# Second attention's softmax: exponentials head by head from PSUM on ScalarE, with the maximum as bias and the row sums from its accumulator

## The chip, the cores and the metric

The kernel runs on one core of one Trainium2 chip. The core has a matrix engine (TensorE, PE in the profile), whose weight loads are listed apart (PEld), a vector engine (VectorE, DVE), an engine for functions and copies (ScalarE, ACT), a general one (GpSimd, POOL) and SyncE (SP), which issues DMAs. Each engine works through its own queue in order; they wait for each other by semaphores. The metric is the device time of one launch in microseconds (us), lower is better.

## The reference, cut to what matters

Two transformer layers of gated cross-attention, each followed by a mixture of experts. The change touches the attention of the second layer alone: 8 batches of 512 tokens with 512 channels attend to 120 context rows, with 16 heads of 32 channels.

```python
q = (x @ wq + bq).reshape(B, SQ, N_HEADS, D_HEAD)
k = (y @ wk + bk).reshape(B, SKV, N_HEADS, D_HEAD)
v = (y @ wv + bv).reshape(B, SKV, N_HEADS, D_HEAD)
scores = jnp.einsum('bqhd,bkhd->bhqk', q, k) / jnp.sqrt(jnp.asarray(D_HEAD, x.dtype))
attn = jax.nn.softmax(scores, axis=-1)
out = jnp.einsum('bhqk,bkhd->bqhd', attn, v).reshape(B, SQ, D_EMBED)
return out @ wo + bo
...
x = x + jnp.tanh(g_xattn[1]) * _L1_xattn_ref(_layernorm(x, axis=-1), ctx_768, ...)
```

All of it is float32.

## The kernel before

The program has five stages, one after the other: attention of layer 1, its experts, attention of layer 2 (`attention1`, the place of the change), the routing of layer 2, its experts. `attention1` lasts from about 2040 to 2547 us of the profiled execution.

Its main loop runs over *bodies* n from -2 to 9, each of eight *steps* s. Bodies 0 to 7 make the softmax of batch n; the work of the neighbouring batches is laid around it, so the bodies before 0 and after 7 only fill and drain. One step handles one block of 128 tokens (`t`, four blocks) and one half of the heads (`cp`, eight heads each). Step u = 8n + s goes like this:

- `scores` (L1912): TensorE writes 128 x 960 scores (8 heads of 120 keys) into one of two PSUM areas of two banks.
- `centre` (L2085, L2089): VectorE takes the maximum of each head and row, then writes the scores less the maximum from PSUM to `Pr` in SBUF.
- `exp` (L2008): ScalarE makes the exponential of all 960 columns in place, with the constant 1/sqrt(32) as scale.
- `total` (L2094, L2097): VectorE sums each head and takes the reciprocal.
- `share` (L1872): GpSimd multiplies `Pr` by the reciprocals.
- two steps later `turn` (L1922): TensorE transposes `Pr` in two halves of four heads, and ScalarE copies each half to `PT` (`keep_turned`, L2003).

Everything else of TensorE is a *fill*, listed by step in `FILLS1`. A fill writes one of two more PSUM banks (`mb`), strictly in turn, and the engine that empties the bank frees it for the fill after the next:

```python
FILLS1 = ((("q", 2), ("r", 1), ("nt", 3)),
          (("q", 3), ("yt", 0), ("r", 2)),
          (("pv", 2), ("yt", 1), ("pv", 3), ("yt", 2), ("r", 3)),
          (("yt", 3), ("o", 0), ("q", 0)),
          (("o", 1),),
          (("o", 2), ("nt", 0)),
          (("o", 3), ("nt", 1)),
          (("q", 1), ("pv", 0), ("pv", 1), ("r", 0), ("nt", 2)))
```

`yt` transposes the normalised tokens (L1945), `q` projects them (L1951), `pv` multiplies P and V (L1955), `o` is the output projection (L1962), `nt` transposes the result's norm (L1966) and `r` makes the router's logits (L1970). ScalarE empties yt (L2019), q (L2022), pv (L2025) and nt (L2027); VectorE empties o (`result`, the residual add, L2105) and r (`logits`, L2125). A written name such as pv3 is the fill ("pv", 3). The fills that belong to later stages of a batch appear only where their batch exists: r starts in step 7 of body 1 and is in step 2 of bodies 2 to 9.

The order within ScalarE's step is: copy of the first half of P, then the emptying of a first fill if that is pv or yt, then the exponentials, then the rest. In step 2 (`BEFORE_EXP`) the second half of P and one more fill are copied ahead of the exponentials; the copies of pv3 and yt2 come behind them. VectorE's step is: `centre`, the norms and adds that fall into the step, `total`, then the emptying of o or r.

Of the kernel before, what the change touches and what calls it, by code (L numbers as in the profile page):

```python
# [19 lines left out]
ALU = mybir.AluOpType  # L20
ACT = mybir.ActivationFunctionType
AX = mybir.AxisListType

P = 128
# [6 lines left out]
CL, CD = 120, 384  # L31
# [1664 lines left out]
HS = 8  # L1696
# [23 lines left out]
def attention1(nc, k, ins):  # L1720
    sems = Semaphores(nc)
    with ExitStack() as ctx:
# [11 lines left out]
        veps3, rstd3 = sb("veps3", [P, QT]), sb("rstd3", [P, QT])  # L1734
        xT, qT = sb("xT", [P, DC, S]), sb("qT", [P, DC, S])
        Pr = sb("Pr", [P, 3, 2, 4, CL])
        smax, ssum, rinv = sb("smax", [P, 3, HS]), sb("ssum", [P, 3, HS]), sb("rinv", [P, 3, HS])
        PT = sb("PT", [P, 2, HS, S])
        OT, N3, N3T = sb("OT", [P, DC, S]), sb("N3", [P, 2, D]), sb("N3T", [P, 2, DC, P])
        bank = k.bank  # L1740
# [13 lines left out]
        r_biased, x3_ready = sem("r_biased"), sem("x3_ready")  # L1754
        filled, emptied = [sem(f"filled{i}") for i in range(2)], [sem(f"emptied{i}") for i in range(2)]
        turned, pt_out = [sem(f"turned{i}") for i in range(2)], [sem(f"pt_out{i}") for i in range(2)]
        s_done, max_done, centred, exp_done = sem("s_done"), sem("max_done"), sem("centred"), sem("exp_done")
        sum_done, rinv_done, p_ready = sem("sum_done"), sem("rinv_done"), sem("p_ready")

        bodies = range(-2, B + 2)  # L1760

# [29 lines left out]
        with nc.Block() as block:  # L1791
# [37 lines left out]
            def _(pool):  # L1829
# [45 lines left out]

                for t in range(QT):
                    root(0, t)
                for n in bodies:
                    if n == 0:
                        pool.wait_ge(wo_in, 48)  # L1880
                        pool.tensor_scalar(bo[:, :], bo[:, :], k.gate[:, 1:2], None, ALU.mult).then_inc(folded, 1)
                        pool.wait_ge(folded, 2)
                    for s in range(STEPS1):
                        if s in NORM3_AT and 0 <= n - 1 < B:
                            root3(n - 1, NORM3_AT[s])
                        if s in ROOT1_AT and 0 < n + ROOT1_AT[s][0] < B:
                            root(n + ROOT1_AT[s][0], ROOT1_AT[s][1])
                        if s in BIAS1_AT and PLAIN <= n + BIAS1_AT[s][0] < B:
                            bias(n + BIAS1_AT[s][0], BIAS1_AT[s][1])
                        if softmax(n):  # L1890
                            if s >= QT:
                                residual(n, s - QT)
                            share(STEPS1 * n + s)

            @block.tensor
            def _(pe):
                def scores(n, s):
                    u, cp, t = STEPS1 * n + s, s // QT, s % QT
                    if s == 0:
                        pe.wait_ge(k_ready, n + 1)  # L1900
                    if t == 0:
                        for ci in range(2):
                            wait_emptied(pe, n, ("q", 2 * cp + ci))
                    if u == 0:
                        pe.wait_ge(kv_in, 48)
                    if u >= 2:
                        pe.wait_ge(centred, u - 1)
                    for ci in range(2):
                        c = 2 * cp + ci
                        for h in range(2):  # L1910
                            r = slice(64 * h, 64 * h + 64)
                            mm = nc.tensor.matmul(Sb[u % 2][:, h, 2 * ci:2 * ci + 2, :], qT[r, c, t * P:t * P + P],  # L1912
                                                  kcur[r, n % 2, c, :, :], start=True, stop=True)
                    mm.then_inc(s_done, 1)
# [72 lines left out]
            def _(act):  # L1987
# [16 lines left out]
                        .then_inc(pt_out[i], 1)  # L2004

                def exp(u):
                    act.wait_ge(centred, u + 1)
                    act.activation(Pr[:, u % 3, :, :, :], Pr[:, u % 3, :, :, :], ACT.Exp, scale=DH1 ** -0.5).then_inc(exp_done, 1)  # L2008

                def empty(n, f):  # L2010
                    kind, a = f
                    if kind in ("r", "o") or not there(n, f):
                        return
                    i = batch_of(n, f)
                    bk_, c_ = fill(i, f)
                    m = mb[bk_]
                    act.wait_ge(filled[bk_], c_)
                    if kind == "yt":
                        x = act.activation(xT[:, :, a * P:a * P + P], chunks(m), ACT.Copy)  # L2019
                    elif kind == "q":  # L2020
                        act.wait_ge(wq_in, 32)
                        x = act.activation(qT[:, a, :], m, ACT.Identity, bias=bq[:, a:a + 1])  # L2022
                    elif kind == "pv":

                        x = act.activation(OT[:, a, :], m, ACT.Identity, bias=bv[:, a:a + 1])  # L2025
                    else:
                        x = act.activation(N3T[:, a % 2, :, :], chunks(m), ACT.Copy)  # L2027
                    x.then_inc(emptied[bk_], 1)
# [26 lines left out]
            def _(dve):  # L2055
# [23 lines left out]
                    dve.tensor_scalar(Y[:, t, :], X[:, i % 4, t, :], mv[:, t, 0:1], rstd[:, t:t + 1], ALU.subtract, ALU.mult)\  # L2079
                        .then_inc(y_ready, 1)  # L2080

                def centre(u):
                    flat8 = smax[:, u % 3, :].rearrange("p (h g) -> p h g", h=2)
                    dve.wait_ge(s_done, u + 1)
                    dve.tensor_reduce(flat8, Sb[u % 2], AX.X, ALU.max).then_inc(max_done, 1)  # L2085
                    dve.wait_ge(max_done, u + 1)
                    if u >= 3:
                        dve.wait_ge(turned[1], u - 2)
                    dve.tensor_tensor(Pr[:, u % 3, :, :, :], Sb[u % 2], flat8.unsqueeze(3).to_broadcast([P, 2, 4, CL]), ALU.subtract)\  # L2089
                        .then_inc(centred, 1)  # L2090

                def total(u):
                    dve.wait_ge(exp_done, u + 1)
                    dve.tensor_reduce(ssum[:, u % 3, :].rearrange("p (h g) -> p h g", h=2), Pr[:, u % 3, :, :, :], AX.X, ALU.add)\  # L2094
                        .then_inc(sum_done, 1)
                    dve.wait_ge(sum_done, u + 1)
                    dve.reciprocal(rinv[:, u % 3, :], ssum[:, u % 3, :]).then_inc(rinv_done, 1)  # L2097

                def result(n, f):
# [32 lines left out]
                for n in bodies:  # L2132
                    for s in range(STEPS1):
                        u = STEPS1 * n + s
                        if softmax(n):
                            centre(u)
                        if s in NORM3_AT and 0 <= n - 1 < B:
                            norm3(n - 1, NORM3_AT[s])
                        if s in NORM1_AT and 0 < n + NORM1_AT[s][0] < B:
                            norm(n + NORM1_AT[s][0], NORM1_AT[s][1])  # L2140
                        if s in ADD_AT and 0 < n + ADD_AT[s][0] < B:
                            add(n + ADD_AT[s][0], ADD_AT[s][1])
                        if softmax(n):
                            total(u)
                        for f in FILLS1[s]:
                            if f[0] == "o" and there(n, f):
                                result(n, f)
                            if f[0] == "r" and there(n, f):
                                logits(n, f)
# [83 lines left out]
```

## Time and profile before

| | |
|---|---|
| median of three runs | 3915.5 us (3915.26 to 3916.49) |
| the profiled execution | 3922.73 us, span from first to last instruction 3921.0 us |
| busy in the span | PE 3700.8 us (94%), DVE 2895.4 (74%), ACT 1886.0 (48%), POOL 1091.0 (28%) |
| mean granted TensorE clock | 0.973 of full speed |

The busy time of an engine is the time in which it had an instruction at work; the share over the span is a mean over stages with different limits, so the stage of the change has to be read by itself. The granted clock of TensorE has two levels, 0.50 (1.2 GHz) and 1.00 (2.4 GHz); a value between them is a mean over a stretch.

### The profile page before, as it was taken

What the parts mean: (1) busy time and instruction counts of PE and PEld (TensorE: products, weight loads), DVE (VectorE), ACT (ScalarE), POOL (GpSimd) and SP (SyncE); (2) the same over time, 40 slices, a digit from 0 to 9 for tenths busy, and PEclk for the clock granted to TensorE, in tenths of its full rate; (3) what the DMA queues carried; (4) which work ended last, traced back from release to release, by engine and by line L of the source; (5) the groups of instructions that cost most, each with busy time, mean ns of one, the idle gap of its engine ahead of it and who ended that gap; (6) DMA issues with size and microseconds to landing.
All of it is one profiled execution on the core that took longest, in us unless ns stands there. A gap on an engine that the chain in (4) does not pass through costs nothing. (4 is left out here: it accounts for less than half of the span.)

```text
span 3921.0 us, 62693 instructions
## 1 busy us (share of the span) xinstructions
PE 3700.8 (94%) x21884; PEld 2919.8 (74%) x21884; DVE 2895.4 (74%) x4523; ACT 1886.0 (48%) x2671; POOL 1091.0 (28%) x1039
## 2 busy tenths in 40 slices
PE   7899999999899999999979999859999999999998
PEld 4556665566468889889965555559999999999997
DVE  5567766676668778787637887477888788888885
ACT  2556555565446555554425454214444444444443
POOL 2222211222001111111005675233333434333332
PEclk9999999999899999999989999859999999999999
DMA  4000001000248787786641231137777777776774
GB/s 164 29 32 13 30 33 35 27 13 22 81 150 282 246 277 254 254 282 205 207 146 57 76 97 55 43 98 213 236 233 234 234 214 237 236 236 211 235 235 128
DMA packets 387248, 597.05 MB, mean 152 GB/s; under 512 B 26592, under 2 KB 192544, under 8 KB 386849
## 3 DMA queue, kind: packets, MB, share of 16 engines
q1 hardware_dynamic: 352865, 522.21, 39.8%
q0 software_dynamic: 24864, 58.54, 6.8%
q10 hardware_dynamic: 9368, 14.33, 1.0%
q8 instruction: 90, 1.47, 0.2%
q14 instruction: 61, 0.50, 0.0%
HBM read 535.88 MB, written 59.12 MB: 152 GB/s over the span
## 5 line engine op out<-in xcount | busy, mean ns | idle before, releaser
L1488 PE MATMUL bank<-e_xh,e_WH 128*128 128x256 f32 x1984 | 563.5, 284 | 9.5 <-DVE e_xl L1360 5.3
L1329 DVE TENSOR_TENSOR e_all<-e_all_raw,e_WH 128x2048 fp32r<-128x2048 f32 x240 | 545.6, 2289 | 36.3 <-ACT e_WH L1323 36.2
L1488 PE MATMUL bank<-e_xh,e_all 128*128 128x256 f32 x1984 | 562.5, 283 | 0.0
L1488 PE MATMUL bank<-e_xl,e_WH 128*128 128x256 f32 x1984 | 562.4, 283 | 0.0
L1323 ACT ACTIVATE e_WH<-e_all_raw 128x2048 fp32r<-128x2048 f32 x240 | 458.2, 1910 | 184.5 <-DMA e_all_raw<-in_w 184.2
L1541 PE MATMUL bank<-e_WH,e_hh 128*128 128x512 f32 x1192 | 473.5, 397 | 0.0
L1541 PE MATMUL bank<-e_WH,e_hl 128*128 128x512 f32 x1192 | 468.4, 393 | 0.0
L1488 PEld LDWEIGHTS bank<-e_xh,e_WH 128*128 128x128 f32 x1984 | 379.3, 191 | 14.7 <-issue 12.9
L1488 PEld LDWEIGHTS bank<-e_xl,e_WH 128*128 128x128 f32 x1984 | 379.3, 191 | 0.9
L1488 PEld LDWEIGHTS bank<-e_xh,e_all 128*128 128x128 f32 x1984 | 379.4, 191 | 0.0
L1564 ACT ACTIVATE e_sil<-bank 128x256 f32<-128x256 f32 x248 | 95.4, 385 | 366.8 <-PE bank L1488 365.4
L1488 PE MATMUL bank<-f_xh,f_wl 128*128 128x256 f32 x960 | 270.7, 282 | 0.0
L1541 PEld LDWEIGHTS bank<-e_WH,e_hl 128*128 128x128 f32 x1192 | 223.8, 188 | 51.5
L703 ACT ACTIVATE a_Pr<-bank,a_nmax 128x632 f32<-128x632 f32 x256 | 201.3, 788 | 122.5 <-DVE a_nmax L817 116.2
L1541 PEld LDWEIGHTS bank<-e_WH,e_hh 128*128 128x128 f32 x1192 | 223.9, 188 | 48.6
L1290 POOL COPY e_icol<-idx 128x2 int32 (+1 forms) x64 | 60.6, 946 | 694.9 <-PE bank L1315 615.8
L1304 POOL TENSOR_SCALAR e_veps<-e_mv 128x2 f32<-128x2 f32 x64 | 56.7, 886 | 658.9 <-DVE e_mv L1346 658.9
L710 ACT ACTIVATE a_PT<-bank 128x512 f32<-128x512 f32 x256 | 148.6, 594 | 171.7 <-PE bank L548 171.6
L1329 DVE TENSOR_TENSOR e_rest<-e_rest_raw,e_WH 128x2048 fp32r<-128x2048 f32 x72 | 164.8, 2289 | 82.0 <-ACT e_WH L1323 82.0
L1541 PE MATMUL bank<-e_all,e_hh 128*128 128x512 f32 x568 | 223.5, 394 | 0.0
L1488 PE MATMUL bank<-f_xh,f_wh 128*128 128x256 f32 x720 | 203.8, 283 | 1.9 <-ACTq L1551 1.9
L535 PE MATMUL bank<-a_kT,a_qT 64*128 64x512 f32 (+1 forms) x1024 | 177.5, 466 | 27.9 <-ACT a_Pr L703 19.6
(379 smaller groups left out, 9187.2 us busy)
## 6 DMA issues: line engine op xcount, KB each, us to landing
e_all_raw<-in_w SPq DMA_DIRECT2D x320, 512.0 KB, 4.6
f_wl_raw<-in_w SPq DMA_DIRECT2D x120, 1024.0 KB, 5.7
e_all_raw<-in_w SPq DMA_DIRECT2D x80, 1024.0 KB, 5.4
e_rest_raw<-in_w SPq DMA_DIRECT2D x72, 1024.0 KB, 5.6
f_X<-in_x SPq DMA_DIRECT2D x32, 256.0 KB, 2.6
f_R<-in_x SPq DMA_DIRECT2D x32, 256.0 KB, 4.1
x<-f_R SPq DMA_DIRECT2D x32, 256.0 KB, 2.0
a_X<-x SPq DMA_DIRECT2D x32, 256.0 KB, 4.9
```

The costliest lines, as they stand in the source:

```text
L535: mm = nc.tensor.matmul(Sb[r][:, a:z], qT[h, held(b, g), qt * P:qt * P + P], kT[h, held(b, g), a:z], start=True, stop=True)
L703: act.activation(Pr[:, slot, :], Sb[r][:, 0:KEYS], ACT.Exp, bias=nmax[:, slot:slot + 1], accum_out=rsum[:, slot:slot + 1]).then_inc(exp_do ...
L710: act.activation(PT[:, r, 0:QT, qt * P:qt * P + P], chunks(ptb[bk]), ACT.Copy).then_inc(pt_out[bk], 1)
L1290: pool.tensor_copy(self.icol[:, 0:t.rm], self.idx_i[:, ds(t.chunk, t.rm)]).then_inc(self.icopied.sem, 1)
L1304: pool.tensor_scalar(self.veps[:, :], self.mv[:, :, 1], EPS, None, ALU.add).then_inc(self.veps_step.sem, 1)
L1323: act.activation(self.WH(p), self.raw(p), ACT.Copy).then_inc(self.high_ready.sem, 1)
L1329: dve.tensor_tensor(self.WL(p), self.raw(p), self.WH(p).bitcast(F32), ALU.subtract).then_inc(self.w_ready.sem, 1)
L1488: mm = nc.tensor.matmul(up[n % RING][:, q * ROWS:q * ROWS + ROWS], w, xx[:, c, :], start=(c == 0 and i == 0), stop=(c == DC - 1 and i == 2))
L1541: mm = nc.tensor.matmul(down[m], h, w, start=(f == 0 and i == 0), stop=(f == FC - 1 and i == 2))
L1564: act.activation(sil[:, n % 2, :], up[n % RING][:, 0:ROWS], ACT.Silu).then_inc(act_done.sem, 1)
```

## The change

VectorE's subtraction and its row sum go. VectorE makes the negated maximum of each head (`greatest`) and, later, the reciprocal (`inverse`). ScalarE reads the scores from PSUM, one head at a time, with the head's negated maximum as a per-row bias, and its accumulator gives the row's sum. The factor 1/sqrt(32), which was the exponential's scale, moves to the queries: to the copy of q out of PSUM and to its bias, which GpSimd scales once. The scores of step u, which free themselves for step u + 2 when their reader is done, now wait for the exponentials (`exp_done`) where they waited for the subtraction (`centred`).

```diff
+                pool.wait_ge(wq_in, 32)
+                pool.tensor_scalar(bq[:, :], bq[:, :], DH1 ** -0.5, None, ALU.mult).then_inc(bq_scaled, 1)
...
-                        pe.wait_ge(centred, u - 1)
+                        pe.wait_ge(exp_done, u - 1)
...
                 def exp(u):
-                    act.wait_ge(centred, u + 1)
-                    act.activation(Pr[:, u % 3, :, :, :], Pr[:, u % 3, :, :, :], ACT.Exp, scale=DH1 ** -0.5).then_inc(exp_done, 1)
+                    act.wait_ge(max_done, u + 1)
+                    if u >= 3:
+                        act.wait_ge(turned[1], u - 2)
+                    for h in range(2):
+                        for g in range(4):
+                            col = slice(4 * h + g, 4 * h + g + 1)
+                            e = act.activation(Pr[:, u % 3, h, g, :], Sb[u % 2][:, h, g, :], ACT.Exp, bias=nmax[:, u % 3, col],
+                                               accum_out=ssum[:, u % 3, col])
+                    e.then_inc(exp_done, 1)
...
-                        act.wait_ge(wq_in, 32)
-                        x = act.activation(qT[:, a, :], m, ACT.Identity, bias=bq[:, a:a + 1])
+                        act.wait_ge(bq_scaled, 1)
+                        x = act.activation(qT[:, a, :], m, ACT.Identity, bias=bq[:, a:a + 1], scale=DH1 ** -0.5)
...
-                def centre(u):
-                    flat8 = smax[:, u % 3, :].rearrange("p (h g) -> p h g", h=2)
+                def greatest(u):
                     dve.wait_ge(s_done, u + 1)
-                    dve.tensor_reduce(flat8, Sb[u % 2], AX.X, ALU.max).then_inc(max_done, 1)
-                    dve.wait_ge(max_done, u + 1)
-                    if u >= 3:
-                        dve.wait_ge(turned[1], u - 2)
-                    dve.tensor_tensor(Pr[:, u % 3, :, :, :], Sb[u % 2], flat8.unsqueeze(3).to_broadcast([P, 2, 4, CL]), ALU.subtract)\
-                        .then_inc(centred, 1)
-
-                def total(u):
+                    dve.tensor_reduce(nmax[:, u % 3, :].rearrange("p (h g) -> p h g", h=2), Sb[u % 2], AX.X, ALU.max, negate=True)\
+                        .then_inc(max_done, 1)
+
+                def inverse(u):
                     dve.wait_ge(exp_done, u + 1)
-                    dve.tensor_reduce(ssum[:, u % 3, :].rearrange("p (h g) -> p h g", h=2), Pr[:, u % 3, :, :, :], AX.X, ALU.add)\
-                        .then_inc(sum_done, 1)
-                    dve.wait_ge(sum_done, u + 1)
                     dve.reciprocal(rinv[:, u % 3, :], ssum[:, u % 3, :]).then_inc(rinv_done, 1)
```

No instruction changes its place; rows are taken out of VectorE's queue and one row of ScalarE's becomes eight. ScalarE's queue in step 2 of body 3 before, from the copy of P's first half to the copy of yt2 (`a_PT` is P transposed, `a_OT` the product with V, `a_xT` the transposed tokens):

```order
L2003 ACTIVATE a_PT<-bank 120x4x128
L2025 ACTIVATE a_OT<-bank,a_bv 128x512
L2003 ACTIVATE a_PT<-bank 120x4x128
L2019 ACTIVATE a_xT<-bank 128x4x128
L2008 ACTIVATE a_Pr<-a_Pr 128x960
L2025 ACTIVATE a_OT<-bank,a_bv 128x512
L2019 ACTIVATE a_xT<-bank 128x4x128
```

The same stretch after the change:

```order
L2005 ACTIVATE a_PT<-bank 120x4x128
L2034 ACTIVATE a_OT<-bank,a_bv 128x512
L2005 ACTIVATE a_PT<-bank 120x4x128
L2028 ACTIVATE a_xT<-bank 128x4x128
L2015 ACTIVATE a_Pr,a_ssum<-bank,a_nmax 128x120 x8
L2034 ACTIVATE a_OT<-bank,a_bv 128x512
L2028 ACTIVATE a_xT<-bank 128x4x128
```

Seven rows before and after: the second copy of `a_OT` (pv3) and the second of `a_xT` (yt2) stay behind the exponentials.

VectorE's queue in steps 6 and 7 of a body before, from the reduce of step 6 to the reduce of step 7 (`a_N` is the result's norm, L2105 the residual add that frees o3's bank):

```order
L2085 TENSOR_REDUCE a_smax<-bank 128x8
L2089 TENSOR_TENSOR a_Pr<-bank,a_smax 128x960
L2118 TENSOR_SCALAR a_N<-a_X,a_mv,a_rstd 128x512
L2094 TENSOR_REDUCE a_ssum<-a_Pr 128x8
L2097 RECIPROCAL a_rinv<-a_ssum 128x8
L2105 SCALAR_TENSOR_TENSOR a_X<-bank,gate,a_X 128x512
L2108 BN_STATS a_bst<-a_X 128x6
L2111 BN_AGGR a_mv<-a_bst 128x2
L2085 TENSOR_REDUCE a_smax<-bank 128x8
```

The same stretch after the change:

```order
L2093 TENSOR_REDUCE a_nmax<-bank 128x8
L2119 TENSOR_SCALAR a_N<-a_X,a_mv,a_rstd 128x512
L2098 RECIPROCAL a_rinv<-a_ssum 128x8
L2106 SCALAR_TENSOR_TENSOR a_X<-bank,gate,a_X 128x512
L2109 BN_STATS a_bst<-a_X 128x6
L2112 BN_AGGR a_mv<-a_bst 128x2
L2093 TENSOR_REDUCE a_nmax<-bank 128x8
```

The subtraction and the row sum are gone from between the maximum and the residual add; the reciprocal, which waits for the exponentials, still stands ahead of the add.

## Rows read from the trace of the kernel before

**Rows 1.** Busy time by engine in the stage: start:end, length, PE PEld DVE ACT POOL, PEclk, DMA.

```profile
2060.00:2520.00 460.00, 437.88 (x2195) 250.09 (x2196) 355.47 (x504) 220.77 (x340) 253.37 (x253) 0.96 0.19 64
```

**Rows 2.** What TensorE waited for, 2060 to 2500: us in total, times, longest.

```profile
PE bank L1970 <- ACT a_OT L2025: 7.8, 7, 3.4
...
PE bank L1951 <- DVE a_X L2105: 3.6, 6, 0.8
PE bank L1922 <- ACT a_PT L2003: 2.7, 3, 1.4
PE bank L1951 <- DVE logits L2125: 1.2, 4, 0.3
...
PE bank L1962 <- DVE a_X L2105: 0.8, 1, 0.8
```

**Rows 3.** Instruction groups of the stage: busy us, mean ns of one | idle before.

```profile
L2089 DVE TENSOR_TENSOR a_Pr<-bank,a_smax 128x960 f32<-128x960 f32 x64 | 74.1, 1157 | 2.2
L2094 DVE TENSOR_REDUCE a_ssum<-a_Pr 128x8 f32<-128x960 f32 x64 | 73.1, 1142 | 24.8 <-ACT a_Pr L2008 24.6 <-issue 0.2
```

**Rows 4.** Timeline of ScalarE in the first attention: start us, length us, instruction.

```profile
121.28 1.13 ACT L726 ACTIVATE a_xT<-bank,a_lxb,a_lxg 128x120 f32<-128x120 f32 x3
...
502.15 0.79 ACT L703 ACTIVATE a_Pr<-bank,a_nmax 128x632 f32<-128x632 f32 x1 [1.90 <-DVE a_nmax L817]
502.84 0.19 ACT L703 ACTIVATION_READ_ACCUMULATOR a_Pr<-bank,a_nmax 128x1 f32 x1
502.93 0.78 ACT L703 ACTIVATE a_Pr<-bank,a_nmax 128x632 f32<-128x632 f32 x1
```

**Rows 5.** Timeline, step 2 of body 4: two rows of ScalarE, one of TensorE.

```profile
2290.54 1.01 ACT L2008 ACTIVATE a_Pr<-a_Pr 128x960 f32<-128x960 f32 x1
2291.45 0.67 ACT L2025 ACTIVATE a_OT<-bank,a_bv 128x512 f32<-128x512 f32 x1
...
2292.17 1.06 PE L1970 MATMUL bank<-a_gw,a_N3T 128*128 128x8 f32 x8 [0.74 <-ACT a_OT L2025]
```

**Rows 6.** Timeline, body 1, end of step 2 and step 3.

```profile
2120.46 0.62 ACT L2019 ACTIVATE a_xT<-bank 128x512 f32<-128x512 f32 x1
...
2121.42 0.60 PE L1945 MATMUL bank<-ident,a_Y 128*128 128x128 f32 x4
```

**Rows 7.** Timeline, body 3, step 7: TensorE, VectorE, ScalarE.

```profile
2262.91 0.65 PE L1922 MATMUL bank<-ident,a_Pr 128*120 128x128 f32 x4
...
2268.39 1.97 PE L1955 MATMUL bank<-a_PT,a_V 120*32 120x512 f32 x16
...
2263.56 0.71 DVE L2105 SCALAR_TENSOR_TENSOR a_X<-bank,gate,a_X 128x512 f32<-128x512 f32 x1
...
2267.66 1.01 ACT L2008 ACTIVATE a_Pr<-a_Pr 128x960 f32<-128x960 f32 x1 [3.48 <-DVE a_Pr L2089]
2268.58 0.67 ACT L2022 ACTIVATE a_qT<-bank,a_bq 128x512 f32<-128x512 f32 x1
```

**Rows 8.** Stretches (TensorE's busy time, then PEclk) and timeline of TensorE, bodies 3, 4, 7.

```profile
2284.00:2294.00 10.00, 9.26 (x73) 1.00 0.20 54
...
2465.30:2471.90 6.60, 6.60 (x22) 0.50 0.00 0
...
2462.61 1.06 PE L1955 MATMUL bank<-a_PT,a_V 120*32 120x512 f32 x8 [0.23 <-ACT a_OT L2025]
2464.57 1.36 PE L1970 MATMUL bank<-a_gw,a_N3T 128*128 128x8 f32 x8 [0.89 <-ACT a_OT L2025]
2465.86 1.97 PE L1912 MATMUL bank<-a_kcur,a_qT 64*128 64x240 f32 x8
...
2474.28 1.08 PE L1912 MATMUL bank<-a_kcur,a_qT 64*128 64x240 f32 x8
...
2244.32 1.08 PE L1912 MATMUL bank<-a_kcur,a_qT 64*128 64x240 f32 x8
...
2249.79 0.47 PE L1912 MATMUL bank<-a_kcur,a_qT 64*128 64x240 f32 x2
```

More of the change, by code:

```diff
@@ L1736, in attention1 @@
         Pr = sb("Pr", [P, 3, 2, 4, CL])
-        smax, ssum, rinv = sb("smax", [P, 3, HS]), sb("ssum", [P, 3, HS]), sb("rinv", [P, 3, HS])
+        nmax, ssum, rinv = sb("nmax", [P, 3, HS]), sb("ssum", [P, 3, HS]), sb("rinv", [P, 3, HS])
         PT = sb("PT", [P, 2, HS, S])
@@ L1756, in attention1 @@
         turned, pt_out = [sem(f"turned{i}") for i in range(2)], [sem(f"pt_out{i}") for i in range(2)]
-        s_done, max_done, centred, exp_done = sem("s_done"), sem("max_done"), sem("centred"), sem("exp_done")
-        sum_done, rinv_done, p_ready = sem("sum_done"), sem("rinv_done"), sem("p_ready")
+        s_done, max_done, exp_done = sem("s_done"), sem("max_done"), sem("exp_done")
+        rinv_done, p_ready, bq_scaled = sem("rinv_done"), sem("p_ready"), sem("bq_scaled")
         bodies = range(-2, B + 2)
@@ L2135, in _ @@
                         if softmax(n):
-                            centre(u)
+                            greatest(u)
                         if s in NORM3_AT and 0 <= n - 1 < B:
@@ L2143, in _ @@
                         if softmax(n):
-                            total(u)
+                            inverse(u)
                         for f in FILLS1[s]:
```

## The prediction, made before the changed kernel was run

> **What bounds the kernel now.** Only the stage of the second attention changes, so I looked for that stage first: the table of busy time by stretch. In its 460 us TensorE has work in 437.88 [rows 1]; VectorE has 355, GpSimd 253, ScalarE 221. TensorE therefore sets the pace, and what the other three shed or take on is worth something only where TensorE stands still for it. The view of waits says where that is: 7.8 us, seven times, for ScalarE's copy of the value product out of PSUM, and 5.6 us, eleven times, for VectorE (3.6 and 0.8 for the residual add, 1.2 for the logits copy) [rows 2]. Everything VectorE can give back is in those eleven pauses. Then I read the timeline of single steps for what stands in front of each awaited instruction in its own queue.
>
> **What is removed.** VectorE loses, 64 times, the subtraction (1.157 us) and the row sum (1.142 us) [rows 3]: 147 us of an engine that is not the bound. The reduce stays (with a negated result), and so does the reciprocal.
>
> **What is added: the price of a head.** ScalarE now makes eight passes of 120 columns with a pointer bias and an accumulator, where it made one of 960 that occupied it for 0.91 us (2290.54 to 2291.45, [rows 5]). The trace has the same form in the first attention, 632 columns wide: the pass starts at 502.15, the accumulator is read at 502.84 and the next pass starts at 502.93 [rows 4], so a pass takes 0.78 us of the queue, its read included. The spans overlap; adding them up (0.79 + 0.19) would be wrong. For 120 columns: three narrow passes with two pointer operands and no accumulator last 1.13 us, the last alone about 0.45, so 0.34 each [rows 4]; with 0.09 for the read that gives at most 0.43. From below: the biased 512-column pass lasts 0.67 us [rows 5] and the biased 632-column one 0.79, 1.0 ns a column, and 0.78 less 512 such columns is 0.27. I take the middle, 0.35 us a head: 2.8 us a step (2.2 to 3.4), which is **1.9 us more in ScalarE's queue** (1.3 to 2.5). Over 64 steps ScalarE goes from 221 to some 342 us of 460, so it doesn't become the bound by its sum. What counts is its order.
>
> The Trainium skill ("ScalarE: Activation LUTs", section "What ACT_TABLE_LOAD costs") puts a pass with a pointer bias at 280 ns plus 0.833 ns a column, less 93 ns of overlap with the next: by estimate 0.29 us for a head before the accumulator's read, 2.3 us for eight, which would make the sum below about 7 us smaller. The 0.78 us of the 632-column pass agrees with it to 0.1 us, the read being on top; it speaks against cutting one pass into eight.
>
> **Step 2, bodies 2 to 7.** ScalarE's queue there holds the exponentials and behind them the copy of pv3, and TensorE's r3 needs that copy, since both use the same PSUM bank. The exponentials start at 2290.54, the copy at 2291.45, and r3 at 2292.17 after a pause of 0.74 us [rows 5]. They can't start earlier without the subtraction: their row shows no idle time of ScalarE ahead of them (that of step 7 shows 3.48 us, [rows 7]), so it is ScalarE's own copies that they follow. So the whole 1.9 us goes onto r3: six bodies, **+11.3**.
>
> **Body 1, step 3 (and body 0).** Without r3, TensorE comes to yt3 at 2121.42; the copy of yt2 that frees its bank begins at 2120.46 and lasts 0.62 [rows 6]. 1.9 us later it ends at 2122.97: +1.6. In body 0 the same pair has somewhat more slack; I put it at +1.2, an estimate from body 1. **+2.8** together.
>
> **Steps 6, 7 and 0.** In body 3 q1 waits for the residual add of o3, which starts at 2263.56 behind the row sum [rows 7]. Without the sum the add starts about 1.1 us earlier, and so with the other VectorE waits: 5.6 us, and about 0.13 us more in each, since the transposes ahead of them are given with a modelled end of 0.65 us (2262.91) that runs past the start of what follows: **-7.0** for the eleven. Some of it comes back one matmul later. The exponentials of step 7 started at 2267.66; without the subtraction and with the earlier add they start near 2265.4, and 2.8 us on, at 2268.2, q1's copy follows with 0.67: 2268.9. TensorE, about 1 us earlier than before, wants to write pv1 (the second half of the 1.97 us that start at 2268.39) near 2268.35 and waits 0.55. Bodies 1 to 6: **+3.3**. If a head costs 0.27 this wait is gone; at 0.43 it doubles.
>
> **Nothing for the rest.** The scores now wait for the exponentials of two steps earlier, done microseconds before. The reciprocal comes up to 0.7 us later in step 2 and some 0.5 us earlier in the other steps, and the transposes that need it run two steps later. The scaled query bias is one GpSimd instruction on 128x4 while TensorE is still at the first query matmuls (0.2 us once if that cover went). The scale in the copy of q is a constant, not a pointer. No DMA is touched.
>
> These terms give 11.3 + 2.8 - 7.0 + 3.3 = **+10.4 us**.
>
> **TensorE's clock.** In step 2 of body 4 the pause of 0.74 us leaves the granted clock at 1.00 (2.4 GHz) [rows 8]. In body 7 two pauses in the same step, 0.23 and 0.89 us, are followed by 6.6 us at 0.50 (1.2 GHz): the scores take 1.97 us instead of 1.08, and the step that starts at 2465.86 ends at 2474.28, 8.42 us, where the same work (scores, eight transposes, one output product) takes 5.47 in body 3, from 2244.32 to 2249.79 [rows 8]. Difference 2.95 us. After the change the pause in step 2 is 0.74 + 1.9 = 2.6 us, longer than the two together that came before the fall. I expect the clock to fall there in each of bodies 2 to 6 (body 7 pays already): 5 x 2.95 = **+14.8**. The Trainium skill ("TensorE: Matmul & The Clock Gate", Part 1) says that half rate is the default and that only activity lifts it; body 7 agrees.
>
> Sum **+25 us**. The profiled execution takes 3922.73 us (span 3921.0), 7 us over the median of the three runs; the rows' differences are added to the median: 3915.5 + 25 = 3940.
>
> **Rivals.**
> (a) The clock holds, or falls in a body or two: the pauses alone, +4 to +14, 3920 to 3930. For it: body 4's single pause did nothing to the clock. Against: the pause grows 3.5-fold.
> (b) A head is dearer than I think, 0.43 or more, or ScalarE's copies of the transposed P come late too: at 0.43 the terms give 15 + 4 - 7 + 7 = 19, with the clock 34; 3949 and up. If passes and accumulator reads didn't overlap (0.37 + 0.2), ScalarE would hold 64 x 3.6 = 230 us more, 451 in all, level with TensorE, and the time would be near 3975. The rows at 502 speak against that.
> (c) Hidden: heads at 0.27 and no fall of the clock. 7.5 + 1.5 - 7 = +2, 3917.
> (d) Faster: eight passes in the time of one, 0.11 us a head. Then step 2 stays as it is, VectorE's waits go (-7), and the 2.7 us that TensorE waits for ScalarE's copies of the transposed P [rows 2] may go as well, with a shorter chain: 3906. The balance tips to faster where a head costs under about 0.2 us; the narrowest pass in the trace costs 0.34.
> (e) The change doesn't do what it says: the row sums still take VectorE. The order of its instructions excludes it.
>
> **Chances.** Forecast with the clock falling in most bodies (3930 to 3949) 0.48; (a) 0.20; (b) 0.12; (c) 0.12; (d) 0.08; (e) none. A measurement of this kernel can tell about 0.2% (7.8 us) from no change. Slower by more: 0.48 + 0.12 + 0.13 of (a) = 0.73; within: 0.07 + 0.12 = 0.19; faster: 0.08. The range leaves out (d), most of (c) and the upper half of (b): 3921 to 3957; where the time is slower, 3928 to 3955.
>
> **What would show it.** Pass of a head: eight starts 0.35 us apart. Step 2: r3 waits near 2.6 us for pv3's copy, granted clock 0.50 behind it in bodies 2 to 6, and step 3 some 3 us longer. Body 1: yt3 waits 1.6 us. q1 waits for the residual add no longer; pv1 waits about half a microsecond for q1's copy. VectorE's busy time in the stage falls by 147 us, ScalarE's rises by 120. I would be wrong if the heads ran closer than 0.25 us, or if the clock stayed up through a pause of 2.6 us.

## The result, and the profile after

The changed kernel takes 3942.12 us (median of 5 runs, 3938.4 to 3945.12), the kernel before beside it 3916.49: a ratio of 1.0058, interval 1.0047 to 1.0069. It is slower by 25.6 us. The profiled executions differ by 22.4 us in span (3943.4 against 3921.0); the traces below can place no more than that.

First the stage as a whole, in the columns of [rows 1]:

```profile
2060.00:2520.00 460.00, 428.26 (x2120) 245.98 (x2120) 228.78 (x371) 332.06 (x1291) 254.88 (x252) 0.95 0.20 65
```

VectorE has given up 127 us, ScalarE has taken on 111, and TensorE is busy for 9.6 us less in the same stretch: it stands still more, and it isn't as far on at 2520. The groups of the softmax (mean ns of one, then idle time ahead):

```profile
L2015 ACT ACTIVATE a_Pr<-bank,a_nmax 128x120 f32<-128x120 f32 x512 | 176.3, 374 | 20.6 <-DVE a_nmax L2093 20.0
L2015 ACT ACTIVATION_READ_ACCUMULATOR a_Pr<-bank,a_nmax 128x1 f32 x512 | 113.1, 221 | 0.0
...
L2093 DVE TENSOR_REDUCE a_nmax<-bank 128x8 f32<-128x960 f32 x64 | 73.1, 1142 | 64.7 <-PE bank L1914 64.7
...
L2098 DVE RECIPROCAL a_rinv<-a_ssum 128x8 f32<-128x8 f32 x64 | 12.8, 199 | 111.6 <-ACT a_Pr L2015 111.4 <-issue 0.2
```

What TensorE waited for, 2060 to 2530 (us, times, longest), against [rows 2]:

```profile
PE bank L1972 <- ACT a_OT L2034: 18.7, 7, 3.5
PE bank L1914 <- ACT a_qT L2031: 5.6, 1, 5.6
PE bank L1924 <- ACT a_PT L2005: 5.2, 3, 2.0
PE bank L1947 <- ACT a_xT L2028: 3.1, 3, 1.4
PE bank L1957 <- ACT a_qT L2031: 2.9, 6, 0.5
```

No wait for VectorE is among them any more, and every one names a copy of ScalarE. The first row was 7.8 us. Where it stands is shown by the timeline of step 2 in body 4, to set beside [rows 5]; ScalarE's heads first, then TensorE's yt2 and r3:

```profile
2300.66 0.37 ACT L2015 ACTIVATE a_Pr<-bank,a_nmax 128x120 f32<-128x120 f32 x1
2300.91 0.22 ACT L2015 ACTIVATION_READ_ACCUMULATOR a_Pr<-bank,a_nmax 128x1 f32 x1
2301.00 0.38 ACT L2015 ACTIVATE a_Pr<-bank,a_nmax 128x120 f32<-128x120 f32 x1
...
2303.01 0.42 ACT L2015 ACTIVATE a_Pr<-bank,a_nmax 128x120 f32<-128x120 f32 x1
2303.25 0.27 ACT L2015 ACTIVATION_READ_ACCUMULATOR a_Pr<-bank,a_nmax 128x1 f32 x1
2303.34 0.75 ACT L2034 ACTIVATE a_OT<-bank,a_bv 128x512 f32<-128x512 f32 x1
...
2301.00 0.66 PE L1947 MATMUL bank<-ident,a_Y 128*128 128x128 f32 x4
2304.15 1.06 PE L1972 MATMUL bank<-a_gw,a_N3T 128*128 128x8 f32 x8 [2.50 <-ACT a_OT L2034]
```

Eight heads take 2303.34 - 2300.66 = 2.68 us, 0.335 each; pv3's copy comes behind them, and r3 stands for 2.50 us where it stood for 0.74. The two other places, step 3 of body 1 and step 7 of body 3, against [rows 6, 7]:

```profile
2126.88 0.67 ACT L2028 ACTIVATE a_xT<-bank 128x512 f32<-128x512 f32 x1
...
2127.61 0.66 PE L1947 MATMUL bank<-ident,a_Y 128*128 128x128 f32 x4 [1.38 <-ACT a_xT L2028]
...
2273.85 0.71 DVE L2106 SCALAR_TENSOR_TENSOR a_X<-bank,gate,a_X 128x512 f32<-128x512 f32 x1
...
2274.61 3.70 PE L1953 MATMUL bank<-a_xT,a_wq 128*128 128x512 f32 x8
...
2279.46 0.72 ACT L2031 ACTIVATE a_qT<-bank,a_bq 128x512 f32<-128x512 f32 x1
...
2280.23 1.06 PE L1957 MATMUL bank<-a_PT,a_V 120*32 120x512 f32 x8 [0.49 <-ACT a_qT L2031]
```

yt3 waits for yt2's copy, q1 doesn't wait for the residual add, and pv1 waits 0.49 us for q1's copy.

Last the clock behind r3's pause: stretches (TensorE's busy time is the first figure after the length, the granted clock the one behind the five engines) and the r3 and scores rows of bodies 2 and 3, to set beside [rows 8]:

```profile
2184.00:2195.00 11.00, 11.00 (x40) 7.63 (x41) 3.08 (x6) 4.73 (x20) 3.87 (x4) 0.73 0.00 0
2246.00:2257.00 11.00, 11.00 (x51) 6.23 (x51) 3.71 (x8) 4.99 (x20) 5.49 (x7) 1.00 0.13 49
...
2183.88 1.88 PE L1972 MATMUL bank<-a_gw,a_N3T 128*128 128x8 f32 x8 [2.49 <-ACT a_OT L2034]
2185.69 1.97 PE L1914 MATMUL bank<-a_kcur,a_qT 64*128 64x240 f32 x8
...
2245.45 1.06 PE L1972 MATMUL bank<-a_gw,a_N3T 128*128 128x8 f32 x8 [2.49 <-ACT a_OT L2034]
2246.44 1.08 PE L1914 MATMUL bank<-a_kcur,a_qT 64*128 64x240 f32 x8
```

The same pause of 2.49 us, the same instructions ahead: in body 2 r3 and the scores run at 1.2 GHz, in body 3 at 2.4.

### The profile page after: what moved, and what is told of

It is laid out like the page before. It is cut to its first block and busy times, and to the rows that moved or that the text cites. A ratio compares the mean times of both kernels' runs of the same rounds, so it can differ in the third digit from the quotient of the medians.

```text
span 3943.4 us, 63526 instructions
## 1 busy us (share of the span) xinstructions
PE 3711.2 (94%) x21884; PEld 2930.9 (74%) x21884; DVE 2771.0 (70%) x4395; ACT 2001.5 (51%) x3631; POOL 1095.4 (28%) x1040
## 5 line engine op out<-in xcount | busy, mean ns | idle before, releaser
L1488 PEld LDWEIGHTS bank<-e_xh,e_WH 128*128 128x128 f32 x1984 | 379.0, 191 | 14.8 <-issue 13.0
```

The costliest lines, as they stand in the source:

```text
L1488: mm = nc.tensor.matmul(up[n % RING][:, q * ROWS:q * ROWS + ROWS], w, xx[:, c, :], start=(c == 0 and i == 0), stop=(c == DC - 1 and i == 2))
```

## The experiments

All are compared by the length of a step, from the start of its scores to the start of the next step's scores in TensorE's timeline. The table has the eight steps (0 to 7) of body 5 of each profiled run, and the stage from the first scores to the last (64 steps); each is one execution. The time in front of the stage's first scores varies by itself (they start between 2060 and 2065 us, also in kernels that are equal up to there). So does the time behind the last scores, with the drain and the last experts (1419 to 1429 us in the kernels that make the whole softmax). So the total says less than the stage.

| kernel | 0 | 1 | 2 | 3 | 4 | 5 | 6 | 7 | stage, us | median total, us |
|---|---|---|---|---|---|---|---|---|---|---|
| before | 7.31 | 7.03 | 6.90 | 9.33 | 5.47 | 5.90 | 6.20 | 9.95 | 432.2 | 3916.4 to 3918.8 |
| changed | 6.75 | 6.86 | 9.56 | 11.54 | 5.48 | 5.90 | 5.90 | 9.73 | 451.7 | 3942.1 |
| e1, pv3 first | 6.75 | 6.86 | 6.47 | 10.13 | 5.47 | 5.90 | 5.90 | 9.74 | 431.0 | 3919.8 |
| e2, pv3, yt2 first | 6.75 | 6.87 | 6.47 | 9.57 | 5.47 | 5.90 | 5.90 | 9.74 | 426.7 | 3915.7 |
| e3, pause filled | 6.74 | 6.87 | 8.74 | 9.34 | 5.46 | 5.91 | 5.90 | 9.73 | 438.3 | 3927.2 |
| e4, one pass, no sum | 6.75 | 6.87 | 6.86 | 9.34 | 5.46 | 5.91 | 5.90 | 8.82 | 413.3 | (3893.9) |
| e5, no accumulator | 6.75 | 6.86 | 8.32 | 12.29 | 5.47 | 5.91 | 5.90 | 8.82 | 434.8 | (3922.4) |
| e6, changed again | 6.75 | 6.86 | 9.56 | 11.58 | 5.47 | 5.90 | 5.90 | 9.73 | 454.6 | 3948.4, one run |
| e7, e2 + add first | 6.75 | 6.87 | 6.47 | 9.57 | 5.47 | 5.90 | 5.90 | 10.65 | 428.7 | 3919.2 |
| e8, e7 + row maximum | 8.43 | 6.87 | 6.47 | 9.64 | 5.47 | 5.90 | 6.37 | 10.78 | 437.7 | 3926.1 |
| e9, before, pv3, yt2 first | 7.31 | 7.03 | 6.47 | 9.34 | 5.47 | 5.91 | 6.19 | 9.95 | 426.8 | 3916.3 |
| e10, e2 + row maximum | 7.40 | 6.87 | 6.47 | 9.36 | 5.47 | 5.90 | 5.91 | 9.34 | 416.7 | 3897.8 |
| e11, e2 + keys early | 6.75 | 6.87 | 6.47 | 9.57 | 5.46 | 5.91 | 5.90 | 9.01 | 421.2 | 3909.8 |
| e12, e10 + add first in 6, 7 | 6.74 | 6.87 | 7.05 | 9.86 | 5.47 | 5.90 | 5.91 | 8.81 | 415.9 | 3901.8 |

The totals in brackets aren't compared: without row sums the gating logits are others, and the last experts can get another share of tokens.

### e1 and e2: is it the place in ScalarE's queue?

In ScalarE's loop, ahead of the exponentials, e1 empties pv3 first; e2 has the added line twice, pv3 and yt2.

```
+                        if s == 2:
+                            empty(n, rest.pop(0))
                         if softmax(n):
                             exp(STEPS1 * n + s)
```

> The changed kernel, with the copy of pv3 in step 2 made ahead of the eight exponentials. Theory (the order in ScalarE's queue costs the time): the six pauses of r3 (2.5 us each, 15.2 us) shrink to about 0.1 us, and the granted clock no longer falls behind them (10.2 us). Now yt2's copy alone stands behind the exponentials: yt3 comes about 2.6 us after the start of r3 and should wait some 0.7 us in each of bodies 2 to 7, and 0.5 us longer than now in bodies 0 and 1, together +5. Sum 15 + 10 - 5 = 20 us less than the changed kernel, 3922 (3917 to 3927). Rival (eight passes with accumulators load ScalarE and PSUM everywhere, the place doesn't matter): within 4 us of the changed kernel, 3938 to 3946. Rival (the place matters, but the clock falls for another reason): 3932.

Measured: 1.0002 of the kernel before (0.9993 to 1.0011), the stage 20.6 us shorter than that of the changed kernel. The rows of step 2 and 3 in body 4 and the stretch behind r3 in body 2:

```profile
2295.12 0.69 ACT L2034 ACTIVATE a_OT<-bank,a_bv 128x512 f32<-128x512 f32 x1 [0.35 <-PE bank L1957]
2295.70 0.35 ACT L2015 ACTIVATE a_Pr<-bank,a_nmax 128x120 f32<-128x120 f32 x1
...
2295.86 1.06 PE L1972 MATMUL bank<-a_gw,a_N3T 128*128 128x8 f32 x8 [0.22 <-ACT a_OT L2034]
...
2299.08 0.66 PE L1947 MATMUL bank<-ident,a_Y 128*128 128x128 f32 x4 [0.57 <-ACT a_xT L2028]
...
2182.00:2193.00 11.00, 10.43 (x45) 5.73 (x46) 4.18 (x8) 7.25 (x34) 6.17 (x7) 1.00 0.12 48
```

ScalarE does the same 512 passes, one copy later or earlier. r3's pause falls to 0.22, the clock stays at 1.00, and the next copy in the queue (yt2's) now makes yt3 wait 0.57 in bodies 2 to 6 (0.7 expected). In body 1 it costs more than the 0.5 us expected: yt3 waits 1.85 us, the clock falls behind it (a mean of 0.88 from 2122 to 2136), and step 3 takes 13.09 us where the changed kernel has 10.94. So these 20 us hang on the place of one copy, not on the load on ScalarE.

> The changed kernel, with the copies of pv3 and of yt2 in step 2 both ahead of the eight exponentials. Theory: r3's pauses (15.2 us) and the falls of the clock (10.2 us) go as in the kernel with one copy ahead, and so do yt3's waits in bodies 0 and 1 (2.7 us); the exponentials come 1.6 us later, which the step after has room for: 28 us less than the changed kernel, 3914, level with the kernel before or up to 4 us below it, as the pauses of 0.65 to 0.89 us that r3 had before go too. Rival (the later exponentials delay the copies of the transposed P of step 3, and TensorE waits there instead, about 1 us in each body): 3922. Rival (the load matters, not the place): 3938 to 3946.

Measured: 0.9990 (0.9981 to 0.9999), another 4.3 us off the stage; yt3's wait is gone too, in body 1 as well. Two places don't gain: in body 0 a query product now waits 2.02 us for yt3's copy, and in body 7 the clock still falls for a while (a mean of 0.85 from 2466 to 2475).

### e3: is it the pause that drops the clock?

```
+                            if f == ("r", 3) and there(n, f) and u is not None:
+                                pe.wait_ge(pt_out[1], u + 1)
+                                for c, w in ((0, 512), (1, 512), (2, 256)):
+                                    nc.tensor.matmul(ptb[1][:, 0:w], wq[:, c, 0:P], wo[:, c, 0:w], start=True, stop=True)
                             do(n, f)
```

> The changed kernel, with three matmuls more that nobody reads (two of 512 columns, one of 256) on TensorE in step 2 between yt2 and r3 of bodies 2 to 7, into the PSUM bank of transposed P that has just been copied out; no copy is moved. Theory (the pause itself drops the clock): the instructions of ScalarE, and with them the start of r3, stay where they are, so the 15 us of pause stay as time, but TensorE works through them, the granted clock stays at 1.00 in bodies 2 to 7, and the 10.2 us of half clock go: 3932. Rival (the clock falls for another reason than the pause): 3942, with the half clock still in two or three bodies. Rival (the filling takes longer than the pause and costs as much as it saves): r3 without a wait and 3938 to 3944.

Measured: 1.0019 (1.0010 to 1.0028). TensorE in body 4, and the clock over that body's 59 us:

```profile
2299.82 0.65 PE L1947 MATMUL bank<-ident,a_Y 128*128 128x128 f32 x4
2300.31 2.31 PE L1989 MATMUL bank<-a_wo,a_wq 128*128 128x512 f32 x6
2302.97 1.06 PE L1972 MATMUL bank<-a_gw,a_N3T 128*128 128x8 f32 x8 [0.34 <-ACT a_OT L2038]
2303.96 1.08 PE L1914 MATMUL bank<-a_kcur,a_qT 64*128 64x240 f32 x8
...
2281.00:2340.00 59.00, 58.17 (x299) 33.18 (x299) 35.26 (x57) 42.90 (x164) 40.04 (x40) 1.00 0.29 91
```

r3 starts 3.15 us after yt2, exactly as in the changed kernel (2301.00 to 2304.15), so no time of the pause is saved. But the matmuls that nobody reads keep the clock at 2.4 GHz in bodies 2 to 7, and the stage is 13.3 us shorter: 10.4 in bodies 2 to 6 and 3.1 in body 7, which had half clock before the change too. Work of no use in a pause pays here, because the pause's price is in what follows.

### e4 and e5: the gain alone, and the price of a head

e4 has one pass of 960 columns that subtracts no maximum and makes no row sums (VectorE still takes the maximum); e5 keeps the eight passes and leaves out `accum_out`, so the row sums.

> The changed kernel with one pass of 960 columns straight from PSUM in the place of the eight; it leaves out the subtraction of the maximum and the row sums (the reciprocal is taken of ones), so only the change's relief of VectorE is left, at no price on ScalarE. Theory: r3's pauses fall back to the 0.65 to 0.89 us of before, VectorE's eleven pauses of before are gone, 7.0 us, and perhaps the 2.7 us of waits for copies of the transposed P: 3906 to 3910. Rival (VectorE's pauses turn into others, the relief is worth nothing): 3916.

Measured: the stage is 18.9 us shorter than before, not 7 to 10. 11.3 of it is in bodies 1 to 7 outside of steps 2 and 3, which is VectorE's relief (step 7 of body 5 from 9.95 to 8.82, step 0 from 7.31 to 6.75); 5.6 is in body 0, the rest in body 7's half clock and small terms. The relief is worth more than the sum of the waits of [rows 2] said.

> The changed kernel without the accumulators: eight passes with the maximum as bias, nothing read behind them; it leaves out the row sums (the reciprocal is taken of ones), so only the times inside the stage are compared, not the total. Theory (a head is a pass of about 0.25 us and an accumulator read of 0.09): eight starts 0.24 to 0.26 us apart, r3's pauses of 2.50 shrink by 0.6 to 0.8 us to about 1.8, pv1's wait of 0.49 goes. Rival (the read is free, the pass itself takes 0.335): starts 0.33 apart, pauses of 2.5 as they are. Rival (the read costs more, the pass is near what 120 of 960 columns take, 0.11): pauses below 0.9.

Step 2 of body 4 (the eight passes in one row, pv3's copy, r3):

```profile
2289.37 2.13 ACT L2016 ACTIVATE a_Pr<-bank,a_nmax 128x120 f32<-128x120 f32 x8
2291.32 0.77 ACT L2034 ACTIVATE a_OT<-bank,a_bv 128x512 f32<-128x512 f32 x1
...
2292.14 1.06 PE L1973 MATMUL bank<-a_gw,a_N3T 128*128 128x8 f32 x8 [1.77 <-ACT a_OT L2034]
```

Eight passes in 1.95 us, 0.244 each, so the accumulator's read takes 0.091 of the 0.335. r3's pause is 1.77 and pv1's wait is gone, as the first theory had it. The pause of 1.77 still drops the clock in bodies 3 to 6.

The Trainium skill ("ScalarE: Activation LUTs", section "What ACT_TABLE_LOAD costs") gave 0.29 us by estimate for this pass; its "Perfetto Trace Analysis", section "Optimizing Scalar/DVE Operations", puts ScalarE's access to PSUM about 42 ns below that to SBUF. Taken together, with the first figure read as one for SBUF, that is by estimate 0.245; the measured 0.244 agrees.

### e6: why not in every body?

The changed kernel, nothing edited.

> The changed kernel again, unchanged. Theory (the pause of 2.5 us stands at the same place in every body, but whether the clock falls behind it is settled by something that shifts from run to run): r3's pauses 2.49 to 2.50 again, the step lengths equal to 0.02 us wherever the clock is at 1.00, and the falls in other bodies than 2, 5, 6 and part of 4; the total moves by about 3 us for each body more or less, 3938 to 3946. Rival (the bodies are set by the program): falls in 2, 5, 6 and late in 4 again.

Measured: 3948.4 us, above the 3938 to 3946 expected. The pauses and the full-clock steps are the same, and the clock falls in bodies 2, 5 and 6 again. But body 3, which kept its clock in the first profile, loses it here, and in body 4 r3 already runs slow:

```profile
2246.00:2257.00 11.00, 11.00 (x40) 6.34 (x39) 3.61 (x7) 4.42 (x19) 4.22 (x7) 0.84 0.13 49
...
2305.73 1.73 PE L1972 MATMUL bank<-a_gw,a_N3T 128*128 128x8 f32 x8 [2.49 <-ACT a_OT L2034]
2307.39 1.97 PE L1914 MATMUL bank<-a_kcur,a_qT 64*128 64x240 f32 x8
```

Over the 18.07 us that steps 2 and 3 take at full clock with the pause, bodies 2 to 6 lost 2.88, 0.00, 1.63, 3.03, 2.89 in the first run (10.4) and 2.83, 1.69, 3.24, 3.07, 2.91 in this one (13.7). The difference of 3.3 is close to that of the two stages (3.0) and of the two profiled times (3945.1 and 3948.4). The pause stands in the program; whether and when the clock falls behind it differs from run to run.

### e7 to e12: is there a version that gains?

> The kernel with pv3's and yt2's copies ahead of the exponentials, and with one more move: VectorE makes the residual add of an output product ahead of the reciprocal of the same step, not behind it. Theory: in step 6 the add waits for the last head of step 6 through the reciprocal (the reciprocal starts at 2266.28, the add at 2266.40, while its product is there from 2264.6); without that the maximum of step 7 is taken 1.5 us earlier, its heads end before q1 is there, and pv1's wait for q1's copy (0.49 us) goes: step 7 from 9.73 to 8.82 us, as in the kernel with one pass, 0.9 us in each of 7 bodies, 6.4 us less than with the two copies moved, 3909. Rival (the reciprocal comes later and the transposed P two steps on waits for it): 3913 to 3918. Rival (ScalarE is busy until then anyway): no change, 3916.

> The same as the kernel with the add ahead of the reciprocal, but with one maximum per row over all eight heads, so that one pass of 960 columns from PSUM with one bias makes the exponentials; the row sums go back to VectorE. Nothing is left out: a softmax is the same whatever is subtracted from a row. Theory (what the change gains is the subtraction of 1.16 us out of the chain, and what it costs is the eight passes): ScalarE is back at 0.9 us a step, no wait of r3, yt3 or pv1 is left, body 0, where the steps are shorter than the heads, gets 3 to 5 us back: 8 us below the kernel with the add moved, 3901 (3898 to 3906). Rival (the row sum of 1.14 us, back on VectorE, delays the reciprocal and with it the transposed P, or the maximum of the next step): no better than the kernel with the add moved, 3908 to 3914.

```
+                        for f in FILLS1[s]:
+                            if f[0] == "o" and there(n, f):
+                                result(n, f)
                         if softmax(n):
                             inverse(u)
                         for f in FILLS1[s]:
-                            if f[0] == "o" and there(n, f):
-                                result(n, f)
```

That is the move of the add, in e7 and e8; both also have the two copies of e2. Both theories failed. e7: 1.0004 (0.9995 to 1.0013), step 7 longer by 0.9, not shorter. e8: 1.0019 (1.0010 to 1.0028). VectorE, GpSimd and TensorE in e7, body 3:

```profile
2257.14 0.17 DVE L2101 RECIPROCAL a_rinv<-a_ssum 128x8 f32<-128x8 f32 x1
...
2257.39 1.79 POOL L1872 TENSOR_TENSOR a_Pr<-a_Pr,a_rinv 128x960 f32<-128x960 f32 x1 [4.60 <-DVE a_rinv L2101]
...
2267.68 1.50 DVE L2122 TENSOR_SCALAR a_N<-a_X,a_mv,a_rstd 128x512 f32<-128x512 f32 x1 [3.25 <-POOL a_rstd L1863]
2269.10 0.73 DVE L2109 SCALAR_TENSOR_TENSOR a_X<-bank,gate,a_X 128x512 f32<-128x512 f32 x1
...
2269.89 3.70 PE L1953 MATMUL bank<-a_xT,a_wq 128*128 128x512 f32 x8 [0.74 <-DVE a_X L2109]
```

and the same of e2, whose body 3 starts 1.9 us earlier:

```profile
2253.81 1.79 POOL L1872 TENSOR_TENSOR a_Pr<-a_Pr,a_rinv 128x960 f32<-128x960 f32 x1 [4.41 <-DVE a_rinv L2101]
...
2264.17 1.49 DVE L2122 TENSOR_SCALAR a_N<-a_X,a_mv,a_rstd 128x512 f32<-128x512 f32 x1 [1.74 <-POOL a_rstd L1863]
...
2266.40 0.71 DVE L2109 SCALAR_TENSOR_TENSOR a_X<-bank,gate,a_X 128x512 f32<-128x512 f32 x1
```

With the add first, the reciprocal of step 4 waits for the output product, and GpSimd, which stood 4.6 us for it, starts its multiplication 3.6 us later (1.7 with the bodies' starts taken off). From there it works through multiplication, root, bias, gathers and residual with gaps of at most 0.3 us, so the root that VectorE's norm of the result (`a_N`) needs comes late, and with this norm the add behind it, by 2.7 us (0.8). Moving one instruction ahead on VectorE went around through GpSimd and came back as a later add. In e8, with the row sum back on VectorE, the query products wait 8.1 us for adds and 5.7 for logits from 2060 to 2500; in e10, which differs from e8 by the place of the add alone, 1.0 and 1.6.

e9 asks what e2's order is worth without the change; e10 takes e8 with the adds where they were; e11 moves ScalarE's copies of the keys from step 5 to step 3 of e2; e12 is e10 with the add and the logits ahead of the row sum in steps 6 and 7 alone.

```
-                    for h in range(2):
-                        for g in range(4):
...
+                    e = act.activation(Pr[:, u % 3, :, :, :], Sb[u % 2], ACT.Exp, bias=nmax[:, u % 3, 0:1])
...
+                    dve.tensor_reduce(nmax[:, u % 3, 0:1], Sb[u % 2], AX.XYZ, ALU.max, negate=True)\
                         .then_inc(max_done, 1)
```

(the maximum of e8, e10, e12; ahead of `inverse`'s reciprocal stands the row sum of the kernel before)

> The kernel before (one subtraction, one pass, one sum), with the copies of pv3 and yt2 in step 2 moved ahead of its exponentials, as in the kernel with the two copies moved. Theory (the move pays by itself, the six pauses of 0.65 to 0.89 us and the half clock of body 7 go, 4.3 + 3 us): 3909 to 3912, that is 4 us or more below the changed kernel with the same move, so that the change is still no gain where its own cost is covered. Rival (the later exponentials put VectorE's row sum, and the residual add behind it, later still): 3916 or more. If it lands above the changed kernel with the same move, the change pays as soon as the order is right.

> One maximum per row over all eight heads, one pass of 960 columns with one bias, the row sum back on VectorE, and pv3's and yt2's copies ahead of the pass; VectorE's adds stay behind the reciprocal, as in the changed kernel. Nothing is left out. Theory (what went wrong with the row maximum was the order of the adds, which sends GpSimd's share and root later): the waits of q1 for the residual add and for the logits, 1.4 us each, go, step 7 falls from 10.8 to about 8.8 and step 0 to 6.75: 3902 to 3908. Rival (the row sum itself keeps VectorE's adds late): q1 waits for the add by 0.5 us or more, 3912 to 3918.

> The changed kernel with pv3's and yt2's copies ahead of the exponentials, and ScalarE's four copies of the next keys (2.4 us) moved from the end of step 5 to step 3, ahead of q0's copy, where ScalarE has room. VectorE's order is that of the changed kernel. Theory: the heads of step 6, and so the reciprocal, come earlier (up to 0.62 us, that is what VectorE waits there), the add and the maximum of step 7 by as much, and pv1's wait for q1's copy (0.49 us in 7 bodies) goes, in body 0 1 to 2 us more: 4 to 5 us below the kernel with the two copies moved, 3911. Rival (VectorE waits for GpSimd's root there, not for the heads): no change.

> The kernel with the row maximum, and in steps 6 and 7 alone VectorE makes the residual add of o3 and the copy of r0's logits ahead of the row sum. Nothing is left out. Theory (an add ahead of the sum hurts only where GpSimd stands waiting for the reciprocal; in step 6 GpSimd is busy until 2373.16, and the reciprocal would end near 2372.8): q1's waits for the add (0.26) and for the logits (0.39) go in bodies 2 to 6, step 7 from 9.34 to 8.82 and step 0 from 7.40 to 6.75, about 4.6 us in all: 3893. Rival (as with the adds moved in every step, GpSimd's share, root and residual slip and the add ends later): step 7 above 10 us, 3905 or more. Rival (q1 waits for something else then): 3898.

Measured: e9 0.9990 (0.9981 to 0.9999), 3916.3 us where 3909 to 3912 was expected, and a stage of 426.8 us, level with e2's 426.7. So with the order mended the change neither gains nor loses: e2 is 3.6 us ahead of e9 in bodies 2 to 6 and 3.3 behind in body 0. e11 0.9974 (0.9963 to 0.9985): step 7 down to 9.01, pv1 without a wait. e10 **0.9940** (0.9926 to 0.9953), 3897.8 us, the lowest of those that make the whole softmax, below both kernels and below the 3902 to 3908 expected. Its steps 7 and 0 (9.34 and 7.40) missed the 8.8 and 6.75 that the theory gave, as the query products still wait in part for adds and logits; 7.0 of the 10.0 us by which its stage is shorter than e2's are in body 0. Its pass, in step 7 of body 5, and its stage:

```profile
2373.83 1.06 ACT L2012 ACTIVATE a_Pr<-bank,a_nmax 128x960 f32<-128x960 f32 x1 [1.77 <-DVE a_nmax L2092]
2375.43 0.69 ACT L2027 ACTIVATE a_qT<-bank,a_bq 128x512 f32<-128x512 f32 x1 [0.53 <-PE bank L1953]
...
2060.00:2520.00 460.00, 443.99 (x2263) 254.05 (x2264) 314.83 (x458) 230.17 (x345) 261.43 (x261) 0.98 0.21 69
```

q1's copy now waits for q1, not q1's reader for the copy. The subtraction is gone from VectorE, ScalarE stays at one pass a step. e12: 0.9956 (0.9942 to 0.9970); steps 7 and 0 fell to 8.81 and 6.74 as expected, but in bodies 3 to 5 yt1 then waits up to 0.70 us for the logits of r2, and nothing is gained over e10 that these runs can tell.

## Why the prediction was right, and where it was not

The total (+25, measured +25.6) is partly luck. Of the profiled 22.4, the stage from the first scores to the last has 19.5: VectorE's net gain was 2.2 larger than forecast and the clock's loss 4.6 smaller, while body 0 cost 1.4 more. Another 2.9 us lie outside the stage, where nothing was forecast, and the 3.2 between 22.4 and the medians' 25.6 are in no trace. Term by term:

- **The head.** 0.35 forecast, 0.335 measured; 1.77 us more in the queue, for 1.9. The rows of the first attention were the right model.
- **r3 in bodies 2 to 7.** +11.3 forecast, +10.9 measured. e1 shows it to be the place: one copy moved takes it away.
- **Body 1, yt3.** +1.6 forecast, +1.60 measured. **Body 0** was put at +1.2 and cost 2.6: I had looked at one pair only. ScalarE is in the way in several of its short steps (TensorE waits 5.2 us there for copies of the transposed P, 2.7 before), and the half clock that follows such waits lasts longer: the query product that starts at 2099.69 takes 6.09 us, with a clock of 0.50 from 2100 to 2104, where the one in the same step before takes 3.60 at 1.00.
- **VectorE's pauses, and pv1.** -7.0 and +3.3 forecast. VectorE's relief is worth 11.3 (e4), and 5.5 of it is given back in step 7 (9.73 against e4's 8.82, six bodies); the net is -5.9 for -3.7. The mechanism was right, both sizes were too small by more than a third: I added up the idle times of the view of waits, but step 6 is 0.29 us shorter in e4 without any wait listed there before, and step 7 by 1.13 for a listed wait of at most 0.8. The starts show what the list leaves out. In step 6 of body 3 before, the product o3 starts 0.69 us behind the transposes ahead of it (2256.70 to 2257.39), in e4 0.49 (2249.32 to 2249.81): it waits for the add, and the modelled 0.65 us of the transposes covers that wait. The product then takes 3.70 for 3.60 us, as its weight loads start with it and not 0.10 ahead. In step 7 q1 starts 1.42 behind the transposes, 0.49 in e4, for a listed wait of 0.77. The 0.13 us that the prediction added to each listed wait was too little, and the unlisted ones of step 6 had no place in it.
- **The clock.** +14.8 forecast, +10.2 measured, +13.5 in e6 (both with 0.2 off for body 7). That a pause of 2.5 us can halve the clock was right, and e3 shows that it is the pause. "In each of bodies 2 to 6" was not: in the first run the fall came in three bodies at once, in one late, and in body 3 not at all, where the clock stayed up through the pause, one of the prediction's own signs of being wrong. The Trainium skill ("TensorE: Matmul & The Clock Gate", Part 1) has it that only activity lifts the clock; e3, at 1.00 over 59 us, agrees.
- **Nothing for the rest.** 2.0 us ahead of the stage's first scores and 0.9 behind the last are left, in parts that vary by more than that between the profiled runs (the table's introduction has the figures); no cause is shown.
- **Sums of busy time.** ScalarE +115 over the whole run (120 forecast), VectorE -124 (147 forecast). The rows that went are as long as forecast, but others grew by 18.5 us: of the 32 rows `a_N` (the result's norm) 22 take about 1.5 us (8 before), the others some 0.54; of the 32 rows `a_Y` (the normalised tokens) eight take 1.05 to 1.52 (none before). Every one of these long rows overlaps a GpSimd add of 128x512 or its multiplication of 128x960, the short `a_N` rows overlap them by 0.13 us at most. The other 4.5 us were not followed.

The rivals: (a) stood closest, as some bodies kept the clock; (d) was right on what free heads would bring, and e4 shows even more.

## What to carry to other kernels

Before moving work to an engine with room, look at what is queued behind the place it lands: here 115 us more on ScalarE did not make it the bound, and the place of one copy behind them cost 21 (e1). Price a pause on TensorE with the clock behind it, and mend it by order (e2) rather than by filling (e3). Then ask whether the arithmetic can take fewer passes: one maximum per row gives the same softmax in exact arithmetic, and it kept the larger part of the gain without the eight passes. What float32 makes of a head whose scores all lie far below the row's maximum, where every exponential of that head can become zero, was not tried here.

## What the runs showed of the hardware that was not expected

- In a dense series on ScalarE the rows grow while the starts stay 0.335 us apart: passes from 0.37 to 0.42, reads from 0.22 to 0.27, and the copy behind them 0.75 where it is 0.69 after an idle time. The cost of a queue is the distance of starts.
- The same program with the same 2.49 us pause kept TensorE's clock in one body and lost it in the next, and in another pattern in the next run: up to 3.2 us each; the two profiled runs differ by 3.3.
- The idle times listed for TensorE came to half of what the relief was worth (5.6 us of 11.3): part of a wait can lie under the modelled end of the matmuls ahead of it, and the weight loads that it holds back add 0.10 us to the product. The distances between starts show both.
- VectorE's row `a_N` of 128x512 takes 0.54 us where a GpSimd add of 128x512 overlaps it by 0.13 us at most, and about 1.5 where one runs beside it throughout (2257.97 and 2271.62 in the changed kernel). Rows grown like this and like `a_Y` took back 18.5 of the 147 us that left VectorE.
